# Moving a filler from x's lower half to the lower half of v's weight

### Which function is being tuned?

```python
xn = _layernorm(x)                                   # x: 16 x 512 x 256, float32
k, q, v = (xn @ W.T + b for W, b in ((Wk, bk), (Wq, bq), (Wv, bv)))
scores = where(causal, q @ k.T * 256 ** -0.5, -inf)
attn = softmax(scores) @ v
x_prev = xn shifted by one row, zeros in front
r = sigmoid((mu_r * xn + (1 - mu_r) * x_prev) @ W_r.T)
key = square(relu((mu_k * xn + (1 - mu_k) * x_prev) @ W_k.T))
out = x + attn + r * (key @ W_v.T)
```

### What was edited?

Two fillers around `x_lo`, of 96 and 32 float32 elements (384 and 128 bytes in each partition), are left out. `x_lo` then lies directly behind `x_hi` (4,096 bytes) and has the same place modulo 512 bytes as it, 288. What follows the second filler keeps its place modulo 512. The weight of v leaves the group of three weights and comes last, with a filler of 32 elements (128 bytes) between its upper and its lower half, so that `w_lo_v` lies at 96 modulo 512; before, both halves had one place modulo 512. No instruction is added, left out or put in another order.

```diff
         sb("filler_a", [P, 40])
         x_hi = sb("x_hi", [P, NC, S], F32R)
-        sb("filler_xl", [P, 96])
         x_lo = sb("x_lo", [P, NC, S], F32R)
-        sb("filler_x", [P, 32])
         x_first, t_first = sb("x_first", [P, NC, P]), sb("t_first", [P, NC, P])
...
         sb("filler_d", [P, 40])
         w_hi, w_lo = {}, {}
-        for names in (("m", "kf"), ("v", "r", "vf")):
+        for names in (("m", "kf"), ("r", "vf")):
             w_hi.update({n: sb(f"w_hi_{n}", [P, NC, D], F32R) for n in names})
             w_lo.update({n: sb(f"w_lo_{n}", [P, NC, D], F32R) for n in names})
             if "m" in names:
                 sb("filler_e", [P, 112])
+        w_hi["v"] = sb("w_hi_v", [P, NC, D], F32R)
+        sb("filler_f", [P, 32])
+        w_lo["v"] = sb("w_lo_v", [P, NC, D], F32R)
```

### Where does the old version spend its time?

The page is one execution under the profiler, slowest core; times in us unless marked ns, Lnnn a source line. Parts: engine busy times, 40 slices in busy tenths (PEclk is TensorE's granted clock), DMA queues, the critical chain, the costliest instruction groups (busy, mean ns, idle before and its releaser), DMA issues.

```text
span 354.1 us, 7104 instructions
## 1 busy us (share of the span) xinstructions
PE 348.5 (98%) x2441; PEld 325.0 (92%) x2441; DVE 308.8 (87%) x672; ACT 271.1 (77%) x609; POOL 212.4 (60%) x178
## 2 busy tenths in 40 slices
PE   8999899999999999999999999999999999999996
PEld 6899899999899999989999998999999999999996
DVE  3799998989989899999989999898899989687855
ACT  4889779595977959697795968779597887958650
POOL 5474838295682839558283855828486582747551
PEclk9999999999999999999999999999999999999999
DMA  8606554685774758485565847657673744646003
GB/s 253 191 33 148 177 134 141 191 195 138 149 204 122 188 170 193 121 188 155 156 171 179 186 128 165 182 148 176 180 166 89 158 143 125 174 131 136 0 2 118
DMA packets 130291, 53.15 MB, mean 150 GB/s; under 512 B 108618, under 2 KB 126544, under 8 KB 130256
## 3 DMA queue, kind: packets, MB, share of 16 engines
q1 hardware_dynamic: 129552, 52.18, 56.1%
q10 hardware_dynamic: 544, 0.52, 0.6%
q0 software_dynamic: 160, 0.01, 0.0%
HBM read 27.14 MB, written 25.56 MB: 149 GB/s over the span
## 4 chain that ended last, share of the span: by engine, by line
PE 91%; ACT 4%; DMA 1%; POOL 1%; issue 1%; DVE 1%; DVEq 0%; POOLq 0%
PE psum L298 29%; PE psum L300 29%; PE psum L299 29%; PE psum L418 2%; DMA bias_rows<-in_L_attn_bv 1%; PE psum L380 1%; ACT probs L618 1%; POOL act_lo L950 1%; PE psum L366 1%; ACT prevr L543 1%; POOL bias_rows L880 0%; PE psum L341 0%; PE psum L443 0%; ACT xn L554 0%; POOL act L946 0%
## 5 line engine op out<-in xcount | busy, mean ns | idle before, releaser
L935 POOL TENSOR_TENSOR x_all<-x_all,gate 128x512 f32<-128x512 f32 x30 | 38.7, 1312 | 90.2 <-DVE x_all L813 90.2
L618 ACT ACTIVATE probs<-psum,neg_max 128x512 f32<-128x512 f32 (+1 forms) x64 | 33.5, 526 | 35.4 <-DVE neg_max L793 35.4
L906 POOL TENSOR_TENSOR mixk_lo<-mixk,mixk_hi 128x1024 fp32r<-128x1024 f32 x15 | 36.2, 2414 | 20.9 <-ACT mixk_hi L561 20.9
L298 PE MATMUL psum<-v_hi,pT_hi 128*128 128x256 f32 x160 | 45.6, 285 | 0.0
L299 PE MATMUL psum<-v_lo,pT_hi 128*128 128x256 f32 x160 | 44.3, 277 | 0.0
L300 PE MATMUL psum<-v_hi,pT_lo 128*128 128x256 f32 x160 | 44.2, 276 | 0.0
L950 POOL TENSOR_TENSOR act_lo<-act,act_hi 128x512 fp32r<-128x512 f32 x31 | 39.4, 1293 | 0.0
L906 POOL TENSOR_TENSOR mixr_lo<-mixr,mixr_hi 128x1024 fp32r<-128x1024 f32 x16 | 38.2, 2390 | 1.1 <-ACT mixr_hi L561 1.1
L298 PE MATMUL psum<-w_hi_vf,act_hi 128*128 128x256 f32 x128 | 35.6, 278 | 1.2 <-POOL act_lo L950 1.2
L946 POOL TENSOR_TENSOR act<-relu 128x512 f32<-128x512 f32 x32 | 32.7, 1042 | 5.7 <-ACT relu L625 5.7
L298 PE MATMUL psum<-w_hi_v,x_hi 128*128 128x256 f32 x128 | 35.6, 278 | 0.0
(11 more groups left out here) (129 smaller groups left out, 1258.3 us busy)
## 6 DMA issues: line engine op xcount, KB each, us to landing
prob_rows<-probs SPq DMA_DIRECT2D x15, 640.0 KB, 2.9
raw_w<-prob_rows SPq DMA_DIRECT2D x60, 160.0 KB, 4.2
x_all<-in_L_attn_x SPq DMA_DIRECT2D x15, 512.0 KB, 4.5
out<-x_all SPq DMA_DIRECT2D x15, 512.0 KB, 4.1
xn_rows<-xn SPq DMA_DIRECT2D x14, 512.0 KB, 2.6
raw_qk<-xn_rows SPq DMA_DIRECT2D x56, 128.0 KB, 3.3
x_all<-in_L_attn_x SPq DMA_DIRECT2D x2, 256.0 KB, 4.2
out<-x_all SPq DMA_DIRECT2D x4, 128.0 KB, 1.7
```

The lines of the kernel that those rows point to most:

```text
L298: nc.tensor.matmul(dst, s_hi, m_hi, start=(n == 0), stop=False)
L618: nc.scalar.activation(probs[:, PROB_AT[i]:PROB_AT[i] + (i + 1) * P], score_tile(i, (i + 1) * P), ACT.Exp, bias=neg_max[:, i:i + 1], accum ...
L906: nc.gpsimd.tensor_tensor(lo[:, :, :], whole[:, :, :], f32(hi[:, :, :]), ALU.subtract).then_inc(lo_ready, 1)
L935: nc.gpsimd.tensor_tensor(x_all[:, b % SLOTS, two, :], x_all[:, b % SLOTS, two, :], gate[b % 2][:, two, :], ALU.add).then_inc(y_ready, 1)
```

### What were the times without the change?

| what | value |
|---|---|
| time, median of 3 runs | 355.49 us (355.31 to 355.71) |
| the profiled execution: its own time, its span | 355.94 us, 354.1 us |
| TensorE matmuls (PE), busy | 348.5 us (98%), 2441 instructions |
| TensorE weight loads (PEld), busy | 325.0 us (92%) |
| VectorE (DVE), ScalarE (ACT), GpSimd (POOL), busy | 308.8, 271.1, 212.4 us |
| granted TensorE clock | 1.00 of full speed |
| chain of waits that ended last | PE 91%, of it L298, L299 and L300 29% each |

### What did the forecast say?

The prediction took TensorE as the bound, so only matmul pace could matter. It priced the address at 0, with 1.5 us that could be won or lost, giving 355.5 us, no change, range 354.0 to 357.1 us.

### Did it help?

New time over old: 1.003, so close to no change.

The changed kernel takes 356.72 us (median of 10 runs, 356.48 to 356.96), the kernel before, timed with it, 355.66 us (10 runs). The ratio is 1.003, with a 95% interval of 1.002 to 1.0039: slower, by 1.06 us.

The account below looks back on a forecast made before the run.

Parts of the forecast that it names:

- The bound: Whole kernel: TensorE, its matmuls filling 98% of the span and its work 91% of the chain of waits.
- The slow part belongs to what the other engines and the DMA do then: t's and v's stages: slow matmuls (0.118 against 0.113 us) put down to other engines and DMA, not addresses.
- a price of 0 for the address: Places of x_lo and w_lo_v: no price of the address read from the rows, so the sum is 0.
- a part that could be won or lost: Matmul pace: 1.5 us either way, if the place decides how reads meet the others' traffic.
- The stages with halves in step are not the slow ones: Stage times: argument against a gain from the address; one v stage runs at 0.118, then 0.113 us, same addresses.
- The strongest way to the other side: x_lo in step stops v's matmuls recovering: 356.9 us; chance of slower by over 0.2% put at 0.30.
- v's loss, put at 1.0 us: v's projection: with x_lo in step, each batch's 13 quick matmuls cost 0.005 us more, 1.0 us over 15 batches.
- The scores, put at 0.4 us slower: Scores, which read x_lo: some 0.4 us more with x_lo in step, second term of the 356.9 us.
- The possible gain, 0.05 us a batch each in t and v: t's and v's projections, against keys and channel mix: 0.10 us a batch in both, about 1.5 us over 15 batches.

### Why was the prediction right in its range and wrong in its mechanism?

The kernel became slower, 356.72 us against 355.66; the forecast was no change, 355.5 us. The main cause: the change puts the lower half of x at the same place modulo 512 bytes as its upper half ("in step"), and with that v's projection no longer gets back from TensorE's slow pace (a matmul of 256 columns every 0.118 us) to its quick one (0.113 us). It hands the slow pace on to the channel mix, whose operands didn't change their places modulo 512. Moving x's lower half alone, with every other tile at its old address, gave the whole loss: 356.65 us against 355.58, with v at 2.83 us instead of 2.77 and the channel mix at 2.83 instead of 2.72.

The bound was right. TensorE fills 98% of the span before and after, no instruction differs, and the time moved through the pace alone.

The step that failed is "The slow part belongs to what the other engines and the DMA do then". It was read from stages that were slow while the DMA share was high. After the change t runs at 2.74 us instead of 2.79 with the DMA share at 1.06, and the channel mix at 2.83 us instead of 2.72 with a share of 0.27. The distances between matmuls repeat within 1 ns over 13 batches, and they are the same in v with a DMA share of 0.67 (the changed kernel) and of 0.82 (both moves made, every other tile at its old address). That fits TensorE's own order of reads better than traffic; that it excludes all traffic is not shown. From that step followed a price of 0 for the address and 355.5 us; the loss was 1.06 us. That 356.72 us still lies in the range of 354.0 to 357.1 us is owed to its width, 1.5 us for a part that could be won or lost, and not to the mechanism.

"The stages with halves in step are not the slow ones" was true of the rows and proved nothing. The channel mix was quick before because v entered it at the quick pace. Two short matmuls placed before the channel mix of the changed kernel, with no address altered, brought its pace from 0.118 to 0.113 us; placed before v, with x's lower half alone in step, they did the same for v and, through it, for the channel mix (2.72 us). These two kernels were timed once each; what they show is in the traces, not in the times. So with halves in step a stage of 256 columns kept either pace here, and v, coming behind t's matmuls of 512 columns, started on the slow one in every trace without such a break.

The strongest way to the other side named the true mechanism for v: `x_lo` in step takes away v's return to the quick pace. Its 356.9 us came near, but of its two terms one was right. v's loss, put at 1.0 us, was 0.83. The scores, put at 0.4 us slower, became 0.43 quicker, and t, which it left out, 0.81 quicker. The channel mix, which it also left out, lost 1.41 us, the largest term. That the total came near was luck: the loss left out (1.41 us) was nearly made up by the gain left out and the scores' wrong sign (1.64 us together).

The possible gain, 0.05 us a batch each in t and v, was sized rightly for t, which took 2.74 us in step, as the keys do; v lost instead. t and the scores together gained 1.24 us, outweighed by 2.24 us in v and the channel mix. But only some 1.0 us of the gain is the place's own: the scores gained 30 ns a batch behind a slow channel mix, and 15 ns behind a quick one with x's lower half still in step (3528 ns before, 3498 ns in the changed kernel, 3513 ns where two short matmuls before the channel mix made it quick).

The move of v's lower weight is no cause of the loss when x is in step: 356.72 us with it and 356.65 without. Alone, with x out of step as before, it costs 2.1 us (357.66 us against 355.58), by 0.11 us in each v stage and 0.03 us in each channel mix.

The Trainium skill, in "SBUF — State Buffer", section "Who interferes with whom", gives TensorE two independent read ports, one for weights and one for the moving operand, and names the port pair of VectorE and GpSimd as the only place of contention. By that alone the place of a tile would be worth nothing; the measured 1.07 us of moving x's lower half alone says that it is worth something. What in TensorE or in the memory turns a place into time, no run here shows.

### What carries over to other kernels?

Where a kernel is bound by TensorE and its operands are read back to back, read the distance from one matmul's start to the next, stage by stage, rather than the mean duration or the busy share. A stage that is slower after a change of layout may have inherited its pace from the stage in front of it: look whether the first matmul is already slow, and whether the distances ever get shorter. Change the place of one tile at a time with everything else held at its address, because the effects need not add (here 1.07 and 2.08 us alone, 1.06 us together), and expect that a place that helps one stage (here t and the scores) can hurt another that reads the same tile.

### What did the runs show of the hardware?

- The same matmul of 256 columns follows the one before it at 0.113 us or at about 0.118 us, at a granted clock of 1.00 throughout (the level of 2.4 GHz), and either pace can last a whole stage of 24 matmuls.
- Between stages of 256 columns the pace passes on. The traces here agree on it: where v ended at 113 ns, the channel mix ran at 113 from the start; where v ran to its end in a regular slow pattern, about 118 ns on average, the channel mix stayed at 118, unless it was broken or its lower half lay out of step.
- From 256 columns to 512 it did not pass on, but turned round: the scores started at 227 ns a matmul (the quick pace of 512 columns) behind a slow channel mix, and at 232 ns behind a quick one. From 512 to 256 columns v started at about 118 ns behind a slow t as behind a quick one, and the gates did so behind quick keys.
- Two matmuls of 128 columns broke the pattern, before v as before the channel mix. They lengthened the stage from 2827 ns to 2952 ns. Placed before the channel mix they cost more than they gave (358.86 us against 356.72); placed before v they brought the channel mix 107 ns a batch as well, and even so the kernel took 357.25 us, against 356.65 without them.
- A lower half 384 bytes out of step, as the weights of TensorE, brought the gates and the channel mix to the quick pace after 6 matmuls and v after 9; with a lower half of the moving operand 128 bytes out of step as well, v never got there (2886 ns).
- The Trainium skill, in "TensorE: Matmul & The Clock Gate", section "Back-to-back issue gap", has 262 cycles for an isolated 256-column matmul at full clock, an estimate of 109 ns by that page. The trace's quick pace, with a weight load for each matmul, is 113 ns, and no stage of 256 columns ran at a quicker pace here.
